# Copies of the attention values out of PSUM: ScalarE in place of VectorE

**Trace summary.** The page is one execution under the profiler, slowest core; times in us unless marked ns, Lnnn a source line. Parts: engine busy times, 40 slices in busy tenths (PEclk is TensorE's granted clock), DMA queues, the critical chain, the costliest instruction groups (busy, mean ns, idle before and its releaser), DMA issues.

```text
span 306.5 us, 6249 instructions; the slowest of 8 cores (302.7 to 306.5 us)
## 1 busy us (share of the span) xinstructions
PE 292.5 (95%) x2305; PEld 243.8 (80%) x2309; DVE 223.9 (73%) x526; ACT 180.5 (59%) x401; POOL 148.2 (48%) x216
## 2 busy tenths in 40 slices
PE   6899999999999999999999999999899999999992
PEld 4799999999989899798998988447466767678772
DVE  3647597988888888565686787778886378657785
ACT  1476768677766767685768675202132387595450
POOL 3016586767567666546455555011171229515311
PEclk9999999999999999999999999999999599999997
DMA  7980000000000000000000000000000000000000
GB/s 133 301 291 20 4 0 1 2 0 2 0 0 3 0 3 0 0 2 0 2 1 3 0 1 2 0 2 0 2 0 2 2 2 0 2 2 2 0 3 17
DMA packets 4139, 6.21 MB, mean 20 GB/s; under 512 B 1642, under 2 KB 2880, under 8 KB 3854
## 3 DMA queue, kind: packets, MB, share of 16 engines
q1 hardware_dynamic: 3678, 5.24, 6.0%
q10 hardware_dynamic: 432, 0.59, 0.9%
HBM read 5.69 MB, written 0.13 MB: 19 GB/s over the span
## 4 chain that ended last, share of the span: by engine, by line
PE 77%; DVE 12%; ACT 4%; issue 3%; DMA 2%; SPq 0%; POOLq 0%; POOL 0%; DVEq 0%; ACTq 0%
PE bank L736 13%; PE bank L738 12%; PE bank L723 6%; PE bank L752 5%; PE bank L921 5%; PE bank L750 5%; PE bank L749 5%; PE bank L1007 3%; PE bank L992 3%; PE bank L707 2%; PE bank L714 2%; PE bank L913 2%; DMA mix<-in_mix_dram 2%; DVE res L1971 2%; PE bank L967 1%
## 5 line engine op out<-in xcount | busy, mean ns | idle before, releaser
L1592 DVE TENSOR_TENSOR ah_l<-bank,ah_h 128x450 fp32r<-128x450 f32 (+1 forms) x88 | 53.7, 610 | 38.1 <-ACT ah_h L1283 37.0
L518 POOL TENSOR_TENSOR prod<-prod,abar 128x450 f32<-128x450 f32 (+1 forms) x44 | 45.7, 1039 | 67.3 <-ACT prod L1291 67.3
L736 PE MATMUL bank<-mix,h_sb 128*128 128x150 f32 x336 | 71.6, 294 | 0.6 <-ACT h_sb L1276 0.6
L1283 ACT ACTIVATE ah_h<-bank 128x450 fp32r<-128x450 f32 (+1 forms) x88 | 47.0, 534 | 42.0 <-PE bank L738 40.3
L738 PE MATMUL bank<-mix,h_sb 97*128 97x150 f32 x336 | 70.4, 290 | 0.0
L736 PEld LDWEIGHTS bank<-mix,h_sb 128*128 128x128 f32 x336 | 56.9, 189 | 5.6 <-ACT h_sb L1276 0.9
L738 PEld LDWEIGHTS bank<-mix,h_sb 97*128 97x128 f32 x336 | 53.4, 190 | 0.0
L1276 ACT ACTIVATE h_sb<-bank 128x512 f32<-128x512 f32 (+1 forms) x86 | 50.7, 595 | 1.8
L526 POOL TENSOR_TENSOR prod<-prod 128x444 f32<-128x444 f32 x41 | 40.2, 979 | 5.9
L723 PE MATMUL bank<-w_hl,y_hl 128*128 128x512 f32 (+1 forms) x86 | 38.0, 446 | 0.5 <-DVE w_hl L1576 0.5
L749 PE MATMUL bank<-ah_h,w_h 128*128 128x450 f32 (+1 forms) x88 | 36.2, 412 | 0.0
(11 more groups left out here) (256 smaller groups left out, 493.0 us busy)
## 6 DMA issues: line engine op xcount, KB each, us to landing
lat_w<-in_lat_w_dram SPq DMA_DIRECT2D x1, 1024.0 KB, 8.5
vw<-in_q_w_dram SPq DMA_DIRECT2D x1, 1024.0 KB, 8.4
rows<-in_rows_dram SPq DMA_DIRECT2D x1, 516.0 KB, 7.6
pT<-in_w_blocks_dram ACTq DMA_DIRECT2D x2, 256.0 KB, 5.1
vw<-in_e_w_dram SPq DMA_DIRECT2D x1, 512.0 KB, 9.3
x_t<-in_x_dram SPq DMA_DIRECT2D x1, 281.2 KB, 7.6
p_sc<-in_mask_dram SPq DMA_DIRECT2D x1, 256.0 KB, 8.6
e_w<-in_e_w_dram SPq DMA_DIRECT2D x1, 256.0 KB, 9.2
```

The costliest lines, as they stand in the source:

```text
L518: ins = tt(nodes, nodes, abar[:].unsqueeze(1).to_broadcast([CH, width // V, V]), ALU.mult)
L736: mm(ah_ps[pair][:, at:at + 2 * V], h0_sb[:, u % 2, 0, chans], mix[:, 0], start=(q == 0), stop=False, skip_group_check=True)
L1283: go(ah_h[:, pair, 0:width], ah_ps[pair][:, 0:width], ACT.Copy).then_inc(ah_high, 1)
L1592: tt(ah_l[:, pair, 0:width], ah_ps[pair][:, 0:width], ah_h[:, pair, 0:width].bitcast(F32), ALU.subtract).then_inc(ah_ready, 1)
```

**Old kernel.**

| what | value |
|---|---|
| three runs | 307.71, 308.81, 308.85 us |
| profiled execution: time, span of its slowest core | 308.27 us, 306.5 us |
| spans of the eight cores | 302.7 to 306.5 us |
| busy share of the span, slowest core | PE 95%, DVE 73%, ACT 59%, POOL 48% |
| chain that ended last, by engine | PE 77%, DVE 12%, ACT 4%, issue 3% |
| eight copies `vw<-bank` on VectorE (L1894) | 680 ns each, 246.4 to 276.1 us |

**Computes.**

```python
def _L1_attn_ref(x, wq, wkv, wo, q_norm_w, k_norm_w):
    q = x @ wq.T
    k, v = split(x @ wkv.T)
    ...
    q = _rmsnorm(_rope(q), q_norm_w)
    k = _rmsnorm(_rope(k), k_norm_w)
    scores = jnp.einsum('bqgtd,bqgsd->bqgts', q, k) * scale
    scores = jnp.where(mask[None, None, None], scores, NEG)
    attn = jax.nn.softmax(scores, axis=-1)
    out = jnp.einsum('bqgts,bqgsd->bqgtd', attn, v)
    return out.reshape(Bx, Tx, -1) @ wo.T
```

**Patch.**

`copy_values` moves from VectorE's program to ScalarE's, as an activation with the function Copy. On ScalarE it stands behind the exponentials of blocks 0, 1 and 3 and ahead of those of block 2. TensorE gets one more wait: the values of block n wait until those of block n - 1 have been copied out of the same bank.

```diff
@@ TensorE, values(n, r) @@
                 pe.wait_ge(vT_ready, 2 * c + 2)
+                wait_if(pe, vw_ready, (n - 1) * 2 + r + 1)
                 wait_if(pe, pT_ready, (n - 2) * 2 + r + 1)
@@ ScalarE @@
+            def copy_values(n):
+                for r in range(2):
+                    act.wait_ge(vw_done, 2 * n + r + 1)
+                    go(vw[:, 2 * n + r], values_ps[r][:], ACT.Copy).then_inc(vw_ready, 1)
+
...
             softmax_exp(0, 0)
             softmax_exp(0, 1)
+            copy_values(0)
             rows_high(1)
             softmax_exp(1, 0)
             square(1, 0)
             square(1, 1)
             softmax_exp(1, 1)
+            copy_values(1)
             square(1, 2)
             key_square(1)
             copy_pT(0)
...
             copy_kT(1)
             query_root(1)
+            copy_values(2)
             softmax_exp(2, 0)
             copy_pT(1)
             softmax_exp(2, 1)
             softmax_exp(3, 0)
             softmax_exp(3, 1)
+            copy_values(3)
             copy_pT(2)
@@ VectorE @@
-            def copy_values(n):
-                for r in range(2):
-                    dve.wait_ge(vw_done, 2 * n + r + 1)
-                    vec.tensor_copy(vw[:, 2 * n + r], values_ps[r][:]).then_inc(vw_ready, 1)
-
...
             scores_max(0, 1)
-            copy_values(0)
             fold_biases()
             lattice_norm(1)
...
             rope(1, 0)
-            copy_values(1)
             rope(1, 1)
...
             scores_max(2, 0)
-            copy_values(2)
             scores_max(2, 1)
             scores_max(3, 0)
             softmax_sum(2)
             scores_max(3, 1)
             take_out(0)
-            copy_values(3)
             softmax_sum(3)
```

**After the run.** Run time went up by 0.67%.

The kernel after the change took 310.31 us (median of seven runs) beside 308.05 us before (seven runs). The ratio is 1.0067, 95% interval 1.0042 to 1.0091: 2.1 us slower (1.3 to 2.8). One of the seven runs after took 329.38 us with one die at a lower clock; ratios and intervals leave out such slow runs, of any kernel. In the profiled executions the slowest core spans 308.4 us in place of 306.5, the spans of the cores are 305.6 to 308.4 in place of 302.7 to 306.5.

What follows compares the result with a forecast made beforehand. TensorE is nearly always busy but released by ScalarE around the change; two copy pairs (2.18 us) less a 0.24 us pause add about 2.0 us: 308.8 + 2.0 = 310.8 us, range 309.0 to 312.8 us.

Steps and rivals of the forecast that it cites:

- Two pairs in the dense stretch, 1.9 to 2.0 us: ScalarE, block 0's exponentials to weight copy: copy pairs of blocks 0 and 1, 2 x 1.09 us, less a 0.24 us pause.
- The 0.24 us pause that was subtracted: ScalarE's idle time before the copy of the rows at 249.14, taken off the 2.18 us of two pairs.
- One path was named: Block 0's weight transposes wait for block 1's copies, queued behind its exponentials on ScalarE; squares and weight copy come behind.
- Later pauses move along and absorb nothing: ScalarE's later pauses wait for TensorE and VectorE, which wait for its squares, so they shift without absorbing the delay.
- Blocks 2 and 3 free: Block 2's pair fits a 2.50 us ScalarE wait; block 3's a 1.05 us one but for 0.1 to 0.3, taken back.
- The other side, 307.6 us: Strongest opposing case: pauses absorb both pairs and VectorE hands TensorE work up to 1.2 us sooner; faster by over 0.5%: 0.07.
- VectorE's relief: VectorE, freed of 1.3 us before chunk two's norm and again before block 2's second maximum, serves TensorE up to 1.2 us sooner.

**Why the prediction was right, and where its sum was off.**

**The main cause.** (All times "at the full clock" here are counted from the start of the first query root, ScalarE's roots for the norms of the first chunk's queries, to a later instruction, in single cores whose granted TensorE clock stayed at 1.00 on the way; ratios are of the slowest of eight cores.) The four copies of blocks 0 and 1 stand in a stretch in which ScalarE goes from exponentials to squares to the copy of the transposed weights without a pause, and TensorE and VectorE wait for those squares. At the full clock that weight copy comes 2.04 us later with the whole change; with useless copies of the same size in the same two places and every real copy still on VectorE it came 2.06 us later; with both blocks' copies left out altogether the time did not move (ratio 1.0004, 0.9985 to 1.0023). So the work added to ScalarE is enough for the whole delay, and VectorE had nothing to gain. The kernel went from 308.05 to 310.31 us, ratio 1.0067 (1.0042 to 1.0091).

**Two pairs in the dense stretch, 1.9 to 2.0 us: right at the full clock, too much in the kind of core that it was read from.** A pair takes 1.12 us, and in the chain of waits the second pair stands with 0.98 us. The 0.24 us pause that was subtracted belongs to a core with a low clock. In such cores the copies cost less: in the slowest core of each profiled execution, both with a granted clock of 0.50 to 0.69 up to 246 us, the weight copy comes 1.29 us later (15.03 us from the root in place of 13.74) and the table load 1.28 us. Their spans differ by 1.9 us because the first root, ahead of every moved copy, came 0.48 us later too, which the change does not explain. So that the forecast of 2.0 us met the 2.1 us of the slowest of eight cores is in part luck. The time before had moved as well, from the 308.8 us that the forecast started from to 308.05 us. The Trainium skill, "VectorE: DVE Perf Modes", section on the TRN2 errata, gives PSUM to SBUF copies as 172 cycles plus the elements at 1.2 GHz for ScalarE and 120 plus the elements at 0.96 GHz for VectorE, by which 512 elements would take an estimated 570 and 658 ns. The trace agrees for VectorE (658 to 691 ns). On ScalarE the copies of the values took more, 579 to 657 ns; two in a row overlap in the timeline, so that a pair shows 1.12 us and adds 0.98 us to the chain.

**One path was named, there are two.** The forecast let the cost of block 0 go through ScalarE's queue. The wait that the change adds to TensorE is a second path: TensorE stands 0.7 to 1.2 us ahead of the values of block 1 until ScalarE has copied block 0, and scores, queries and squares come behind. With VectorE making these copies as late, and ScalarE free, the weight copy came 1.34 us later; with ScalarE making them, 1.38 us. For block 0 alone this path is the longer one, as one pair of useless copies comes to an estimated 1.03 us (half of 2.06). The two run side by side: block 0 alone cost 1.38 us and block 1 alone 0.96 us, and both together 2.04 us, not 2.34, which is what occupying ScalarE twice gives without any hold (2.06).

**"Later pauses move along and absorb nothing": wrong by 0.43 us.** From the weight copy to the second query root the kernel before takes 7.42 us at the full clock, the one after 6.99 us. Before, the rotary products of VectorE wait for GpSimd there, after for ScalarE's squares (timelines of VectorE, core 1 before and core 4 after):

```profile
255.49 1.38 DVE L1882 TENSOR_TENSOR rope_cs<-bank,trig_f 128x512 f32<-128x512 f32 x2 [1.08 <-POOL qr L633]
```

```profile
258.38 1.29 DVE L1892 TENSOR_TENSOR rope_cs<-bank,trig_f 128x512 f32<-128x512 f32 x2 [0.86 <-ACT diag L1403]
```

GpSimd was behind by its divide of the softmax weights (1.90 us). After the change that divide starts only 1.0 us later from the root (10.36 us in place of 9.36) and the squares 2.0 us later, so it has caught up. This is read from the timelines, no run tests it; but the same 0.4 us comes back with block 0 alone (1.38 to 0.97 us) and with block 1 alone (0.96 to 0.51 us). The forecast read the slowest core, whose low clock had already brought that stretch to 7.07 us, and so could not see this slack.

**Blocks 2 and 3 free: right up to the table load ahead of the experts.** With only their copies on ScalarE that load came 0.04 us later at the full clock, and ScalarE's pauses fell from 2.50 to 1.52 and from 1.05 to 0.32 us. With the whole change it came 1.68 us later. Behind it the change takes another 0.2 us (24.03 for 23.8), which no step foresaw. With blocks 2 and 3 alone on ScalarE this part took 23.85 to 23.93 us, but with the copies of blocks 0 and 1 left out, and nothing added to ScalarE, 23.84 to 23.97 us, so it need not come from ScalarE. In one core it shows as a 0.22 us gap of VectorE ahead of a reciprocal of 0.17 us; what makes the gap stays open.

**The clock was not foreseen.** A first fall of the granted clock, near 238 to 246 us, shows in some cores of every kernel, the one before included. A second fall of the granted clock, behind 256 us and ahead of TensorE's last matmuls, shows in none of 24 cores of the three profiles in which neither TensorE nor ScalarE was put behind (the kernel before, the copies of blocks 2 and 3 alone on ScalarE, those of blocks 0 and 1 left out), and in 1 of 8 cores after the change, 2 with block 0's copies alone on ScalarE, 3 with block 1's, 3 with VectorE making those of block 0 late and TensorE held for them, 7 with the useless copies on ScalarE. The level is 0.50, so 1.2 GHz in place of 2.4, and a short fall costs about 1.3 us up to the table load (41.72 beside 40.45 us with block 0's copies alone on ScalarE). In each of these kernels TensorE had one or two waits of 0.6 to 1.2 us in the 12 us before, and in the 24 cores none of over 0.42 us there; but cores without the fall had the same waits. The Trainium skill, "TensorE: Matmul & The Clock Gate", section "HAM oscillation — how this bites in real kernels", tells of waits inside a kernel that bring the clock down; the traces agree in part. Second falls came only where TensorE had such a wait (these are for copies and squares, not for DMA), but more waiting did not bring more of them: after the change each core had two waits, 1.3 to 1.8 us together, and one core of eight fell; with the useless copies five of eight cores had a single one of 1.04 us, and seven fell. What decides between them stays open. Over all the executions that were timed such kernels run at a lower clock: the mean granted clock of a core is 0.988 before, 0.985 with block 0 alone, 0.986 with block 1 alone, 0.987 with TensorE held and 0.980 with the useless copies. With block 0 alone the mean span of a core grew by 1.3 us and the slowest of eight by 2.0 us (1.4 to 2.7), beside 1.0 us at the full clock. The falls would account for the difference, but no run removes them, so this is not shown.

**The other side, 307.6 us,** rested on the pauses absorbing both pairs and on VectorE's relief reaching TensorE. Only 0.43 us was absorbed, and the relief was worth nothing: with the copies of blocks 0 and 1 on no engine the table load came as before (39.44 and 39.45 us, before 39.44 to 39.50).

**What to carry to other kernels.**

An engine busy for 59% of the span can still be without a pause where the work is to go: read its timeline in that stretch, and price a copy there at what it adds to the chain (here 0.98 us a pair). When a copy out of a shared bank moves behind other work, look also at who refills the bank, since that engine's hold is a second path that can be the longer one (here 1.34 us). Where small waits of TensorE are added, look at the granted clock behind them in every core; and rows from a core with a low clock hide slack that the other cores have.

**What the runs showed of the hardware.**

- Waits of TensorE of 0.6 to 1.2 us were followed by falls of the granted clock to 0.50, for some 3.4 us, in one to three of eight cores; with the useless copies on ScalarE (a wait of 1.04 or 1.05 us ahead of the squares, in three cores another of 0.46 to 0.57 us) in seven of eight cores, for 3.4 to 10 us. Eight cores with the same program did not behave alike.
- The same 2 us of occupation on ScalarE cost 3.3 us (2.4 to 4.3) with useless copies and 2.1 us (1.3 to 2.8) with the real change; at the copy of the transposed weights of block 0 both stood 2.04 to 2.06 us behind, and the second fall of the clock came in seven cores of the one and in one core of the other.
